# Gate and up weight tiles of chunks two and three, quantised as rows in SBUF and turned back by DMA transposes

## The diff under test

The 14 tiles of the second and third chunk are no longer turned back by TensorE. ScalarE and VectorE read the quantised rows `qd` in SBUF and write the high and low parts as f16 rows, also in SBUF, and two transposing DMAs for each tile, issued by SyncE, put them into `wq`. The products of a chunk wait for these DMAs (`s_wb`), and ScalarE waits for the DMAs of one tile before it writes the high rows of the next. GpSimd and ScalarE, which waited for TensorE's turn (`QW.T`) before they overwrote `qd`, wait for the low rows (`QW.lo`). On SyncE's queue the stores of the turned down weights are issued between the DMAs of the first tiles of the third chunk. The semaphore of the half identity is merged with another.

```diff
+        def w_parts(c):
+            rows = (None, xs[0], qd[1][:, :])[c].bitcast(F16)
+            return rows[:, 0:D], rows[:, D:2 * D]
...
# SyncE
-            for f in range(FT):
+            def w_back(c, j):
+                for s, ready in enumerate((QW.hi, QW.lo)):
+                    sp.wait_ge(ready, j + 1)
+                    sp.dma_start(wqtile(c, j, s), w_parts(c)[s], transpose=True).then_inc(s_wb, 16)
+
+            def store_wd(f):
                 n = P if f < FT - 1 else FL
                 sp.wait_ge(s_wdc, f + 1)
                 sp.dma_start(wdt_dram[f * P:f * P + n, :], wd_bounce[f % 4][0:n, :]).then_inc(s_wds[f % 4], 16)
 
+            for j in range(CJ[1], CJ[2]):
+                w_back(1, j)
+            for i in range(3):
+                for f in range(4 * i, min(4 * i + 4, FT)):
+                    store_wd(f)
+                w_back(2, CJ[2] + i)
             sp.wait_ge(s_w1st, 16)
             sp.dma_start(keep[:, :].rearrange("p (a n) -> p a n", a=3),
                          acc_dram[0:3].rearrange("a p n -> p a n")).then_inc(s_aw, 16)
+            for j in range(CJ[2] + 3, NW):
+                w_back(2, j)
...
# GpSimd, pair0
-                pool.wait_ge(QW.T, j)
+                pool.wait_ge(QW.lo, j)
                 dequantised(QW, j, qa[2], small[2], NBX, qd[2])
...
# TensorE, pair0, pair1 and behind them
-                if last:
-                    turn_back(QW, j, qd[2], 6)
                 gate_up(0, t + 1, 1)
-                if not last:
-                    turn_back(QW, j, qd[2], 6)
...
-                turn_back(QW, j, qd[0], 6)
-            pe.wait_ge(QW.lo, J1)
+            pe.wait_ge(s_wb, 32 * (J1 - J0))
...
-            pe.wait_ge(QW.lo, NW)
+            pe.wait_ge(s_wb, 32 * (NW - J0))
...
# VectorE; w_low takes the place of low2 for chunks 1 and 2
+            def w_low(c, j, src):
+                hi, lo = w_parts(c)
+                v.wait_ge(QW.hi, j + 1)
+                V.scalar_tensor_tensor(out=lo, in0=src, scalar=1.0 / LEVEL, in1=hi, op0=ALU.mult,
+                                       op1=ALU.subtract).then_inc(QW.lo, 1)
...
# ScalarE; w_high takes the place of high2 for chunks 1 and 2
-                kept(QW, j, dst, 7, LEVEL, QW.T, j)
+                kept(QW, j, dst, 7, LEVEL, QW.lo, j)
+
+            def w_high(c, j, src):
+                act.wait_ge(QW.dq, j + 1)
+                if positive(j - J0):
+                    act.wait_ge(s_wb, 32 * (j - J0))
+                A.activation(w_parts(c)[0], src, ACT.Copy, scale=1.0 / LEVEL).then_inc(QW.hi, 1)
```

More of the change, by code:

```diff
@@ L216, in ffn_kernel @@
         n_xs, n_xT, n_hi, n_lo = (sem(f"norm_{s}") for s in ("rows", "turned", "high", "low"))
-        s_ident = sem("half_identity_ready")
+        s_wb = sem("gate_up_levels_landed")
         s_xst = [sem(f"x_turned_stored{g}") for g in range(NG)]
@@ L226, in ffn_kernel @@
         s_mask, s_mb, s_wm = sem("mask_sums_and_flags"), sem("mask_block_sums"), sem("attn_weight_masked")
-        s_at, s_atc = sem("lr_a_turned"), sem("lr_a_copied")
+        s_at, s_atc = sem("lr_a_turned"), sem("lr_a_copied_and_half_identity")
         s_w1f, s_w1s = sem("attn_weight_summed"), sem("attn_scale_ready")
@@ L718, in _ @@
                 if j + 1 == J0:
-                    pe.wait_ge(s_ident, 1)
+                    pe.wait_ge(s_atc, 2)
                     pe.wait_ge(s_xg[0], 16 * KT)
@@ L1137, in pair0 @@
                 if not first:
-                    low2(1, j - 1, 6)
+                    w_low(1, j - 1, qd[2])
                 if new:
@@ L1196, in _ @@
             wd_max(0)
-            low2(1, CJ[2] - 1, 6)
+            w_low(1, CJ[2] - 1, qd[2])
             h_mult(0, NT - 1, 1)
@@ L1213, in pair1 @@
                     if not first:
-                        v.wait_ge(QW.T, j)
-                        low2(2, j - 1, 6)
+                        w_low(2, j - 1, qd[0][:, :])
                     w_tile(j, 0, 7).tail()
@@ L1230, in _ @@
                 pair1(i)
-            low2(2, NW - 1, 6)
+            w_low(2, NW - 1, qd[0][:, :])
             h_mult(1, WD0 - NT - 1, 1)
@@ L1451, in _ @@
             act.wait_ge(s_pool, 8)
-            A.activation(ident16[:, :], ident[:, :], ACT.Copy).then_inc(s_ident, 1)
+            A.activation(ident16[:, :], ident[:, :], ACT.Copy).then_inc(s_atc, 1)
             root(0)
@@ L1563, in pair0 @@
                 if not first:
-                    high2(1, j - 1, 6)
+                    w_high(1, j - 1, qd[2])
                 x_high(t + 1)
@@ L1582, in _ @@
             pair0(NT // 2 - 1, last=True)
-            high2(1, CJ[2] - 1, 6)
+            w_high(1, CJ[2] - 1, qd[2])
             silu(0, NT - 1, 1)
@@ L1593, in pair1 @@
                     silu(1, t - 1, 1)
-                    high2(2, j - 1, 6)
+                    w_high(2, j - 1, qd[0][:, :])
                 w_kept(j, qd[0])
@@ L1607, in _ @@
             pair1(NW - J1 - 1, more=False)
-            high2(2, NW - 1, 6)
+            w_high(2, NW - 1, qd[0][:, :])
             silu(1, WD0 - NT - 1, 1)
```

## The computation

```python
def nvfp4_qdq(x, select_num):            # blocks of 16 along the last dim, the last 128 channels kept
    s = jnp.maximum(jnp.max(jnp.abs(x)) / (448.0 * 6.0), 1e-12)
    xb = (x / s).reshape(x.shape[:-1] + (D // BLOCK, BLOCK))
    sb = jnp.clip(jnp.max(jnp.abs(xb), axis=-1, keepdims=True) / 6.0, 1e-12, 448.0)
    a = xb / sb
    q = jnp.sign(a) * FP4_LEVELS[jnp.digitize(jnp.abs(a), FP4_BOUNDS)]
    dq = (q * sb).reshape(x.shape) * s
    return jnp.where(keep, x, dq)

xn = layernorm(x)                                          # 2048 rows of 512
xq = nvfp4_qdq(xn[:, up_reorder_index], 128)
wg = nvfp4_qdq(w_gate[:, up_reorder_index], 128)           # 1376 x 512
wu = nvfp4_qdq(w_up[:, up_reorder_index], 128)             # 1376 x 512
h = silu(xq @ wg.T) * (xq @ wu.T)
hq = nvfp4_qdq(h[:, down_reorder_index], 128)
wd = nvfp4_qdq(w_down[:, down_reorder_index], 128)
out = x + xn @ masked(w_attn).T + hq @ wd.T * mlp_output_scale + xn @ lr_A @ lr_B
```

## Where the time went without the edit

| what | value |
|---|---|
| time, median of 3 runs | 556.07 us (552.87 to 557.52) |
| profiled execution | 552.35 us, span 550.5 us |
| TensorE matmul busy | 478.1 us, 87% of the span |
| VectorE busy | 400.3 us, 73% |
| ScalarE busy | 211.5 us, 38% |
| GpSimd busy | 141.7 us, 26% |
| share of the chain that ended last: TensorE | 68% |
| mean granted TensorE clock | 0.955 |

### Its profile

The page is one execution under the profiler, slowest core; times in us unless marked ns, Lnnn a source line. Parts: engine busy times, 40 slices in busy tenths (PEclk is TensorE's granted clock), DMA queues, the critical chain, the costliest instruction groups (busy, mean ns, idle before and its releaser), DMA issues.

```text
span 550.5 us, 7427 instructions
## 1 busy us (share of the span) xinstructions
PE 478.1 (87%) x2574; PEld 265.1 (48%) x2574; DVE 400.3 (73%) x670; ACT 211.5 (38%) x365; POOL 141.7 (26%) x145
## 2 busy tenths in 40 slices
PE   5861396869999999999998979999996699999993
PEld 2661364435555554555544445666542244444441
DVE  2887999477888777577577677866596999999610
ACT  2743484434444444233321213232253454444320
POOL 6733601103333331000441000000033344444410
PEclk9987698989999999999999999999999699999998
DMA  8999853573111220022539000002294888888872
GB/s 258 379 407 371 279 196 83 179 267 124 52 39 38 58 57 0 34 83 77 167 115 295 11 19 1 0 1 78 78 137 56 138 128 143 139 137 135 136 115 36
DMA packets 82667, 69.45 MB, mean 126 GB/s; under 512 B 51664, under 2 KB 64976, under 8 KB 82608
## 3 DMA queue, kind: packets, MB, share of 16 engines
q1 hardware_dynamic: 72672, 40.00, 26.6%
q0 software_dynamic: 9968, 29.10, 22.9%
HBM read 35.33 MB, written 26.41 MB: 112 GB/s over the span
## 4 chain that ended last, share of the span: by engine, by line
PE 68%; DVE 13%; issue 4%; DMA 4%; SPq 4%; ACT 3%; POOL 2%; POOLq 0%; DVEq 0%; ACTq 0%
PE ps L584 20%; PE ps L586 20%; PE ps L585 20%; PE ps L575 6%; SPq L354 2%; DVE amx L985 2%; PE ps L684 1%; POOL RH L459 1%; DMA RH<-in_L_ffn_w_up_dram,dix 1%; DMA out_dram<-qd 1%; DMA RX<-RW 1%; DVE wmx L980 1%; DMA gate_up_turned_dram<-RH 1%; SPq L363 1%; DVE RX L974 1%
## 5 line engine op out<-in xcount | busy, mean ns | idle before, releaser
L585 PE MATMUL ps<-RW,RX 128*128 128x512 f16 (+1 forms) x432 | 156.5, 362 | 0.0
L584 PE MATMUL ps<-RW,RX 128*128 128x512 f16 (+1 forms) x416 | 150.6, 362 | 0.6 <-DVE RH L1118 0.6
L586 PE MATMUL ps<-RW,RX 128*128 128x512 f16 (+1 forms) x416 | 150.4, 361 | 0.0
L584 PE MATMUL ps<-RD,RX 128*128 128x512 f16 x176 | 67.7, 385 | 10.0 <-DMA RX<-RW 7.6
L575 PE MATMUL ps<-ident,RH 128*128 128x128 f32 x272 | 45.2, 311 | 29.2 <-ACT RH L1487 19.6
L1118 DVE SCALAR_TENSOR_TENSOR RH<-ps,sc,RH 128x512 f32 (+2 forms) x48 | 32.6, 679 | 51.0 <-ACT RH L1546 51.0
L585 PE MATMUL ps<-RD,RX 128*128 128x512 f16 x176 | 67.7, 385 | 0.0
L586 PE MATMUL ps<-RD,RX 128*128 128x512 f16 x176 | 67.6, 384 | 0.0
L1546 ACT ACTIVATE RH<-ps,sc 128x512 f32<-128x512 f32 (+2 forms) x48 | 30.8, 641 | 84.7 <-PE ps L586 84.6
L585 PEld LDWEIGHTS ps<-RW,RX 128*128 128x128 f16 (+1 forms) x432 | 42.6, 99 | 39.4 <-issue 1.3
L586 PEld LDWEIGHTS ps<-RW,RX 128*128 128x128 f16 (+1 forms) x416 | 41.0, 98 | 41.4 <-issue 1.5
(11 more groups left out here) (161 smaller groups left out, 750.6 us busy)
## 6 DMA issues: line engine op xcount, KB each, us to landing
RH<-in_L_attn_data_dram SPq DMA_DIRECT2D x8, 512.0 KB, 10.3
x_turned_dram<-RX SPq DMA_DIRECT2D x16, 256.0 KB, 5.4
gate_up_turned_dram<-RH SPq DMA_DIRECT2D x3, 1024.0 KB, 12.2
out_dram<-qd POOLq DMA_DIRECT2D x12, 256.0 KB, 4.7
RD<-in_L_ffn_w_down_dram SPq DMA_DIRECT2D x1, 2752.0 KB, 9.6
w_down_turned_dram<-RH SPq DMA_DIRECT2D x10, 256.0 KB, 2.2
out_dram<-RH SPq DMA_DIRECT2D x8, 256.0 KB, 3.5
out_dram<-in_L_attn_data_dram POOLq DMA_DIRECT2D x2, 1024.0 KB, 10.6
```

What stands on the lines that cost most here:

```text
L584: nc.tensor.matmul(dst, lh, rh, start=first, stop=False)
L585: nc.tensor.matmul(dst, lh, rl, start=False, stop=False)
L586: return nc.tensor.matmul(dst, ll, rh, start=False, stop=last)
```

## Expected

The prediction took TensorE to bound the kernel where the change acts. It put 5.3 us off in the loops against 2 us lost at the second boundary, 3.3 us off, from 556.1 to about 552.5 us, range 546.5 to 558.5.

## Timing with the edit

The edit cost 1.9% of the run time.

The changed kernel took 568.57 us (median of 4, 561.46 to 570.65) beside 555.2 us for the kernel before (552.87 to 557.52): a ratio of 1.0194, 95% interval 1.0142 to 1.0247. Medians here are over all runs, while ratios leave out the runs that count as slow (over 1.5% above the fastest of the same kernel), among them the 570.65 us, which is also the profiled one. The kernel is slower by about 13 us, outside the range of the prediction.

What follows compares the result with a forecast made beforehand.

Steps and rivals of the forecast that it cites:

- TensorE bounds the loops, and one turn back is 0.44 us: Both loops: TensorE is the limit, so twelve turns back removed between full stretches take 12 x 0.44 = 5.3 us off.
- The first boundary ends where it ends now: First boundary: 1.5 us of turn and wait go, transposes take some 3 us; next chunk still starts near 225, nothing won.
- At the second boundary the transposes take 4 to 6 us, some 2 us are lost: Second boundary: with DMA share 0.96, transposes take 4 to 6 us; start at 300 to 302 instead of 298.79, about 2 lost.
- the way to the other side: Last transposes land 10 us or more after issue, or first-loop transposes delay x gathers: about 560 us; over 1% slower, 0.16.
- The sum: Whole kernel: 5.3 - 2 = 3.3 us off, from 556.1 to about 552.5 us.
- Behind the boundary everything shifts together: After the second boundary: all later work moves by the same amount, with no further gain or loss put down.

## Review

### Why the prediction was wrong

The main cause: at the end of the second loop the last two weight tiles have to go through transposing DMAs while GpSimd is sending 4 MB of x to the output through the same DMA engines, and a transpose issued into this traffic landed in 12.2 us instead of 2.4. The last tile's transposes came behind this one: they waited for its row buffer, and with a buffer of their own for its place in the queue. TensorE stood still for 12.64 us there, where it had waited 1.46 us, and came back at half the clock, which cost about 3 us more. With the sending of x held until the transposes had landed and nothing else changed, the kernel took 549.3 us instead of 568.6, and the wait was 1.77 us; the kernel before with the same sending held took 555.7 us, no less than without.

Point by point:

- **"TensorE bounds the loops, and one turn back is 0.44 us": right in the second loop, too large in the first.** From turn to turn a pair of the first loop went from 13.03 to 12.75 us, 0.28 us less and not 0.44. TensorE now reaches the turn back of x at once and finds it not ready: the turns of x and of the next weight tile took 1.04 us in the chain instead of 0.88. GpSimd dequantised x at 147.52 for 0.84 us, so until 148.36, and the turn began at 148.49; before, it was ready at 146.71, the turn began at 147.18. So by these times the path of x through VectorE and GpSimd bounds the shorter loop; no run was made on it. In the second loop a pair went from 11.23 us (285.66 to 296.89) to 10.80 us (283.48 to 294.28), as forecast. Both loops with the boundary between them gave 4.1 us, 5.3 had been put down.
- **"The first boundary ends where it ends now": right.** The low rows of the last tile were ready at 222.01 (221.9 forecast), the transpose landed 2.41 us later (3 estimated), and the next chunk started 88.69 us after the second pair's mark, where it had taken 90.8 us: the gain of the loop was kept and 0.1 us added.
- **"At the second boundary the transposes take 4 to 6 us, some 2 us are lost": the step that failed.** The full DMA engines had been read from the profile (a share of 0.96), and even the way to the other side named them, but the price was taken as a transpose's own time, some 3 us, with a factor of up to two. The boundary cost 10.7 us and the clock. Three things were missing. First, the size of the wait: the low part of the last tile but one got its first packet 3.9 us behind its issue instead of 1.2, and its 544 packets then took 7.6 us instead of 0.8, one for one with the packets of x. Second, it was met twice in a row: the high rows of the last tile share a buffer with those of the tile before, whose transposes were caught, so ScalarE stood from 289.8 to 300.2. This was not the cause by itself, since with a buffer of its own for the last tile the idle time was 13.6 us; in all four kernels that stalled, TensorE restarted 0.9 to 2.7 us behind the last landing of what was sent of x. Third, the idle time was priced at its length only.
- **The clock: not in the sum.** The granted clock was 1.00 until TensorE had been idle a while, 0.50 from 300 us to its restart, 0.51 on average from 306 to 313, and 1.00 again behind; at the lower of the two levels (1.2 GHz) a matmul of a product took 0.43 us in the chain, at full clock 0.22. The stretch from the restart to a fixed later mark took 66.67 us instead of 63.11. With the sending of x held it took 63.65, so about 3.0 of the 3.6 us belong to the wait; the rest is a short fall to 0.50 further on (336.8 to 340.2), which the kernel with the sending held has as well.
- **The way to the other side: named, and half of it came.** The prediction had said that the last transposes might land 10 us or more after their issue, or the gathers of x in the first loop be held up, for about 560 us, and gave a loss of over 1% a chance of 0.16. The first came, at 568.6 us. The second did not: with the second chunk's tiles alone turned by DMA the kernel took 552.2 us.
- **The sum: a slip.** 556.1 - 3.3 is 552.8, not 552.5; it decides nothing.
- **"Behind the boundary everything shifts together": true to the all-reduce of h, not certain behind it.** From it to the end the profiled executions took 154.9 us before and 161.5 us after. The transposes of h landed in a median of 3.8 us in the one and 5.6 us in the other, and TensorE met them late 6 times, not once. But this is not a consequence of the wait: with the traffic held the profiled execution had the same 5.5 us and took 159.6 us from there, and with only the plain copies held, or cut small, in spite of waits of 9.3 and 12.4 us, it was 3.9 and 3.8 us, and 156.6 and 154.4 us. It differs between executions, and why is open.

Had the prediction priced that boundary by what was in flight (the traffic, issued at 287.3 to 289.3 us, landed 8.5 to 16.6 us behind its issue in the trace of before, so until about 306 us), it would have put TensorE's restart near 306 instead of 300 to 302, a loss of 7 us instead of 2, and the result near 558 us, or 561 with 3 us for the clock: an estimate, still short of 568.6.

### What to carry to other kernels

Work that goes from a busy engine to the DMA engines buys a dependence on the large transfers that are in flight when its last pieces are issued. So for each place where an engine must wait for such a DMA, list the large transfers issued shortly ahead, and reckon with their landing, not with the small DMA's own time, as the end (here TensorE restarted 0.9 to 2.7 us behind it); then move those transfers behind the wait if they have slack (here they had some 100 us, and one wait on GpSimd turned a loss of 1.9% into a gain of 1.1%). Where the same change sits at two boundaries, price each by itself: at the quiet one it cost nothing.

### What the runs showed of the hardware

- A transpose of 128 KB from SBUF to SBUF landed in 2.4 us on quiet DMA engines and in 11.0 to 16.2 us behind 2 to 4 MB of traffic from GpSimd's queue, though SyncE issued it.
- It is 544 packets, mostly of 256 bytes. On quiet engines the first came 1.2 us behind the issue and the data took 0.8 us; in the traffic the first came 3.3 to 4.1 us behind, and beside packets of 2 KB the two queues took turns one for one, so that the data took 6.4 to 7.6 us. It could land before transfers issued ahead of it (at 300.1, those at 300.8 and 303.4 us).
- Cutting the 2 MB of plain copies from pieces of 64 KB into rows of 2 KB left TensorE's wait at 12.4 us (12.64 with the large pieces).
- TensorE's granted clock fell to 0.50 within its idle time of 12.64 us and was 0.51 on average in the 7 us behind 306 us, in which it restarted (0.50 within 9.26 us of idle time as well); after idle times of 1.46 and 1.77 us it stayed at 1.00.
- Reading 128x512 f32 from SBUF instead of PSUM changed little: ScalarE's high part took 0.62 instead of 0.59 us, VectorE's low part 0.68 to 0.69 us in both kernels.
